# The scoring stage's node mix on TensorE in three pieces between the steps of a group

## The edit

The transposition and the mix matmuls of a node tile leave the heads of TensorE's turns. The transposition now stands behind step 1 of the odd group. The mix is cut into its two output halves, which stand behind step 0 and step 1 of the even group. ScalarE's copy of the transposed tile moves from the head of its odd turn to the head of its even turn. The matmuls and their operands are the same as before.

```diff
@@ -897,6 +897,16 @@
     return run
 
 
+def tile_behind(q, s, i, lag):
+
+    s, i = s - lag, i
+    s, i = s % RING, i + s // RING
+    if s % 2:
+        return None
+    t = 2 * i + s // 2
+    return None if isinstance(t, int) and not 0 <= t < NN else (t, s // 2, i)
+
+
 def score_edges_and_mix(nc, c, wparts, hrows, htab, mtab, attr_parts, dlrows, src, block_row, tile_row, alpha, msg, mix,
                         ksum, b_out, qtab, xntab, ytab, ss, keytab, key_rows, cuttab, cut_rows, cut, cuts_within):
 
@@ -1017,6 +1027,11 @@
                                                 hrows[:, bass.ds(blk[k], 1), :].rearrange("p o n -> p (o n)"),
                                                 start=True, stop=True)
                     last.then_inc(hdst_made, 1)
+                    turned, attended = tile_behind(q, s, i, 1), tile_behind(q, s, i, 2)
+                    if turned and k == 1:
+                        transpose_q(*turned)
+                    if attended and k < KC:
+                        attend(*attended, k)
 
             def transpose_q(t, s, i):
                 pe.wait_ge(qz_ready, t + 1)
@@ -1026,19 +1041,20 @@
                     last = nc.tensor.transpose(qT_ps[:, k, :], qz[:, s, k * P:(k + 1) * P], c.ident[:])
                 last.then_inc(qT_made, 1)
 
-            def attend(t, s, i):
-                pe.wait_ge(qT_ready, t + 1)
-                if again(t, 1):
-                    pe.wait_ge(h_ready, t)
-                for m in range(KC):
-                    for k in range(KC):
-                        nc.tensor.matmul(att_ps[:, m, :], qT[:, s, k * P:(k + 1) * P], mix[:, k, m * P:(m + 1) * P],
-                                         start=(k == 0), stop=False)
-                    last = nc.tensor.matmul(att_ps[:, m, :], c.ones[:], b_full[:, m * P:(m + 1) * P],
-                                            start=False, stop=True)
-                last.then_inc(att_made, 1)
-
-            pipeline(pe, NQ, [(1, mix_tile(transpose_q), NM), (2, mix_tile(attend), NM), (0, expand)], R)
+            def attend(t, s, i, m):
+                if m == 0:
+                    pe.wait_ge(qT_ready, t + 1)
+                    if again(t, 1):
+                        pe.wait_ge(h_ready, t)
+                for k in range(KC):
+                    nc.tensor.matmul(att_ps[:, m, :], qT[:, s, k * P:(k + 1) * P], mix[:, k, m * P:(m + 1) * P],
+                                     start=(k == 0), stop=False)
+                last = nc.tensor.matmul(att_ps[:, m, :], c.ones[:], b_full[:, m * P:(m + 1) * P],
+                                        start=False, stop=True)
+                if m == KC - 1:
+                    last.then_inc(att_made, 1)
+
+            pipeline(pe, NQ, [(0, expand), (2, lambda q, s, i: None, NM)], R)
 
         @block.scalar
         def _(act):
@@ -1098,7 +1114,7 @@
                     act.wait_ge(cut_in, 16 * 2 * HEADS)
                     nc.scalar.activation(cut[:, 1:RL], cut[:, 1:RL], ACT.Copy, accum_out=cuts_within[:])
 
-            pipeline(act, NQ, [(1, mix_tile(copy_qT), NM), (3, mix_tile(squares), NM), (0, relu), (0, keep),
+            pipeline(act, NQ, [(2, mix_tile(copy_qT), NM), (3, mix_tile(squares), NM), (0, relu), (0, keep),
                                (0, spread_s_src, NQ + 2), (0, fetch_cuts)], R, straight=NQ)
             for s in range(R):
                 act.wait_ge(rows_out[s], 16 * len(range(s, NG - EARLY, R)))
```

## What the kernel has to compute

```python
# the edge scores (graph attention)
alpha = jnp.einsum('ehd,hd->eh', h_src, a_src) + jnp.einsum('ehd,hd->eh', h_dst, a_dst)
enc = jax.nn.relu(edge_attr @ edge_W.T + edge_b).reshape(-1, H, D)
alpha = alpha + jnp.sum(enc * h_dst, axis=-1)
alpha = jnp.where(alpha >= 0, alpha, 0.2 * alpha)
...
# the node mix (linear attention), and its residual
z = 1.0 / (jnp.einsum('bnhd,bhd->bnh', q, k.sum(axis=1)) + EPS_ATTN)
out = jnp.einsum('bnhd,bhdm,bnh->bnhm', q, kv, z)
out = out.reshape(B, N, D)
return out @ w_out + b_out
...
h = x + linear_attention(rmsnorm(x, w_norm1), w_qkv, w_out, b_out)
return h + rmsnorm(h, w_norm2)
```

## The kernel as it stood

| what | value |
|---|---|
| median of 3 runs | 2947.12 us (2946.5 to 2953.04) |
| profiled execution, its time | 2950.55 us |
| profiled execution, its span | 2948.8 us |
| busy share of the span | TensorE 79%, VectorE 67%, ScalarE 32%, GpSimd 39% |
| scoring stage, first to last one-hot (L1116, 110 times) | 367.6 to 1236.9 us |
| in 1000 to 1100 us: busy | TensorE 76.72, VectorE 90.26, ScalarE 42.07, GpSimd 76.52 |
| in 1000 to 1100 us: granted TensorE clock | 0.93 of full speed |

### Profiler output for the unedited kernel

The page is one execution under the profiler, slowest core; times in us unless marked ns, Lnnn a source line. Parts: engine busy times, 40 slices in busy tenths (PEclk is TensorE's granted clock), DMA queues, the critical chain, the costliest instruction groups (busy, mean ns, idle before and its releaser), DMA issues. The chain is left out here.

```text
span 2948.8 us, 49885 instructions
## 1 busy us (share of the span) xinstructions
PE 2327.4 (79%) x10496; PEld 1656.7 (56%) x10497; DVE 1963.8 (67%) x4279; ACT 945.7 (32%) x2390; POOL 1160.4 (39%) x1086
## 2 busy tenths in 40 slices
PE   2888577786777777626999999652699999999997
PEld 1555355564555555414666666442466776677765
DVE  6445589988887998888888888684234334433343
ACT  5445244443444444423333333210111111111111
POOL 4067577777777777111111110067121111211121
PEclk9999789988998999958999999755799999999998
DMA  6779688899988888306888888586122222222221
GB/s 163 253 244 301 225 260 276 283 291 272 294 279 269 285 277 280 88 0 193 266 270 270 267 267 260 169 280 235 42 35 34 33 33 33 34 34 33 33 35 24
DMA packets 301578, 532.17 MB, mean 180 GB/s; under 512 B 48063, under 2 KB 183036, under 8 KB 288684
## 3 DMA queue, kind: packets, MB, share of 16 engines
q1 hardware_dynamic: 227596, 287.51, 31.6%
q0 software_dynamic: 58736, 135.68, 19.2%
q10 hardware_dynamic: 15152, 108.04, 9.4%
HBM read 346.81 MB, written 184.23 MB: 180 GB/s over the span
## 5 line engine op out<-in xcount | busy, mean ns | idle before, releaser
L544 POOL DMA_INDIRECT msg<-htab,big x784 | 772.6, 986 | 337.9 <-issue 236.3
L1016 PE MATMUL banks<-big,onehotT 128*128 x1760 | 521.1, 422 | 57.9 <-DVE eprod L1127 57.4
L1444 PE MATMUL banks<-msg,onehot 128*128 128x264 f32 x1760 | 463.2, 395 | 0.0
L1879 POOL DMA_INDIRECT out<-big,node x105 | 163.3, 1555 | 708.0 <-DVE big L1984 700.8
L1016 PEld LDWEIGHTS banks<-big,onehotT 128*128 128x128 f32 x1760 | 326.6, 206 | 128.1 <-issue 79.7
L1932 PE MATMUL banks<-w,big 128*128 x1680 | 381.5, 380 | 2.4 <-DVE big L1975 2.4
L1910 PE MATMUL banks<-big 128*128 x840 | 379.8, 595 | 0.4 <-issue 0.2
L1051 ACT ACTIVATE enc<-banks 128x528 f32<-128x528 f32 x440 | 268.1, 609 | 333.5 <-PE banks L1010 246.2
L1932 PEld LDWEIGHTS banks<-w,big 128*128 128x128 f32 x1680 | 320.3, 191 | 90.9 <-issue 52.4
L1127 DVE TENSOR_TENSOR eprod<-banks,enc 128x528 f32<-128x528 f32 x440 | 304.8, 704 | 94.4 <-PE banks L1016 62.8
L1444 PEld LDWEIGHTS banks<-msg,onehot 128*128 128x128 f32 x1760 | 300.7, 190 | 69.8 <-issue 0.6
(11 more groups left out here) (322 smaller groups left out, 2679.5 us busy)
## 6 DMA issues: line engine op xcount, KB each, us to landing
msg<-mtab SPq DMA_DIRECT2D x440, 264.0 KB, 3.5
mtab<-msg ACTq DMA_DIRECT2D x98, 1056.0 KB, 5.5
dl_all<-dlrows SPq DMA_DIRECT2D x110, 256.0 KB, 6.4
big<-xs SPq DMA_DIRECT2D x105, 132.5 KB, 2.1
msg<-htab,big POOLq DMA_INDIRECT x784, 4.2
big<-in_w1t SPq DMA_DIRECT2D x8, 1024.0 KB, 10.9
w<-in_w2t SPq DMA_DIRECT2D x8, 1024.0 KB, 12.1
att_cols<-attr_parts SPq DMA_DIRECT2D x330, 24.0 KB
```

Source lines behind the costliest of these rows:

```text
L544: nc.gpsimd.indirect_dma_start(msg[:, slot, k, :], None, htab, bass.IndirectOffsetOnAxis(ap=src[:, t:t + 1], axis=0)).then_inc(gathered, 16)
L1016: last = nc.tensor.matmul(hdst_ps[b][:, e, :], onehotT[:, s % 2, 2 * k + e, :], hrows[:, bass.ds(blk[k], 1), :].rearrange("p o n -> p (o n)"),
L1444: last = nc.tensor.matmul(bank(mine[k]), onehot[:, s, 2 * k + e, :], msg[:, s, 2 * k + e, :], start=False, stop=(e == 1), skip_group_check ...
```

## Forecast, written ahead of the run

The prediction took VectorE to set the pace where the change acts; a residual addition about 2.6 us later, taken as 2.4 us for each of 49 tiles, adds 118 us, giving 3065 us, range 3010 to 3105 us.

## Timing with the edit

The kernel now needs 3.7% more time.

The kernel became slower: 3055.9 us against 2946.8 us before, medians of runs on the same chip, a ratio of 1.0366 (95% interval 1.0345 to 1.0387), or 109 us more. The profiled executions have spans of 3050.1 us against 2948.8 us, 101.3 us apart. One of the four runs of the first experiment's kernel, at 7858.9 us, lies far outside the others and is left out of its ratio; what held it up is not known.

What follows compares the result with a forecast made beforehand.

Steps and rivals of the forecast that it cites:

- VectorE bounds the stage, and the mix costs nothing where it stood: VectorE sets the pace; the even group's mix, 1.34 us on TensorE, ends before VectorE reaches the residual addition.
- The residual addition would start about 2.6 us later: On VectorE, the addition needs both mix pieces, the second ending near 1056.95 behind step 1, against its start at 1054.36.
- Nothing is made up inside the pair of groups: TensorE's step 2 waits for the first product behind the late addition, so the delay stays: 127 us over 49 tiles.
- The discount: Groups without rows to keep and lower-clock stretches where TensorE limits should lose less: 2.4 us per tile, 118 us.
- The copy ahead of the relu: ScalarE's copy of the transposed tile, 0.37 us, stands ahead of the even group's first relu, moving it to about 1054.28.
- The way to the other side: Both pieces end before the residual; the freed group head saves some 45 us of VectorE waits: 2902 us, faster at 0.06.

Runs made afterwards that it cites:

- the first experiment: The changed kernel with VectorE's residual addition, and the squares and store behind it, one turn later: 3000.4 us, ratio 1.0171 to the kernel before.

## Afterwards

### Why the prediction was right

The main cause of the measured outcome: in the changed kernel the mix of a node tile ends after VectorE has come to the residual addition that needs it. VectorE sets the pace of the scoring stage, and it now stands there 126.2 us (0.0 before), 2.58 us for each of 49 tiles. The kernel went from 2946.8 to 3055.9 us. Two kernels that differ in one place alone show it, both with the mix in two pieces, the first behind step 0, and with transposition and copy where they were. With the second piece behind step 1 the kernel took 3028.7 us and VectorE waited 88.3 us at the addition; with the second piece behind step 0 as well it took 2947.6 us and VectorE waited 2.9 us there for TensorE.

VectorE's waits account for the stage in every kernel that was run, to within 10 us. The columns are the waits of VectorE ahead of the residual addition and of the products (for TensorE and ScalarE alone), and the time from the first to the last of VectorE's one-hot instructions, one of which opens each group:

| kernel | residual, us | products, us | sum | stage, us | against before: waits / stage |
|---|---|---|---|---|---|
| before | 0.0 | 75.1 | 75.1 | 869.3 | |
| after | 126.2 | 59.4 | 185.6 | 972.8 | +110.5 / +103.5 |
| after, residual addition and squares one turn later | 0.0 | 120.9 | 120.9 | 912.3 | +45.8 / +43.0 |
| only the pieces, behind steps 0 and 1 | 88.3 | 70.8 | 159.1 | 947.9 | +84.0 / +78.6 |
| both pieces behind step 0, old copy | 2.9 | 71.0 | 73.9 | 871.1 | -1.2 / +1.8 |
| only the late transposition and copy, mix whole at the head | 80.8 | 121.2 | 202.0 | 1005.6 | +126.9 / +136.3 |

The whole idle time ahead of the products is 14 to 22 us more than that in each kernel (94.4 us before, 74.0 after), nearly all of it in waits of under 0.15 us each, for which the rows name no releaser. By the whole idle time ahead of both, the differences from before are +105.8, +41.6, +79.2, -0.6 and +129.6 us, in the order of the table.

Point by point:

- VectorE bounds the stage, and the mix costs nothing where it stood. Right. Put wholly behind step 0, with the old copy, the mix again costs nothing (2947.6 us). By the Trainium skill, "Perfetto Trace Analysis", section "Optimization Strategy", one finds, within a regime, the gaps on the engine that is being optimized and the semaphore that it waits for; the trace agrees, as VectorE's gap of 126.2 us names the mix, while TensorE, with more busy time over the span (2336.8 against 1962.9 us), does not bound this stage.
- The residual addition would start about 2.6 us later: copy to its new place, piece, step 1, piece. Right in order, and in size for the usual tile: 2.41 us in the pair of groups that answers to the one it was worked out from, and 2.62 us on the mean over the 33 tiles with kept rows and full clock. That the mean over all 49 is as near, 2.58 us, is in part luck: ten tiles without kept rows waited 1.06 us, and six with the lower clock in their wait 4.87 us, and these nearly cancel.
- Nothing is made up inside the pair of groups, 127 us over 49 tiles. The waits were 126.2 us. But some was made up, so this step was wrong by 20 us: the products waited 74.0 us instead of 94.4. The waits less that are 106 us (the profiled spans differ by 101, the medians by 109), or 2.2 us per tile, where 2.4 was taken.
- The discount, from 2.6 to 2.4 us per tile, because groups without rows to keep and stretches at the lower clock should lose less. The first reason holds: the ten tiles without kept rows waited 1.06 us on the mean. The second did not show. The 12 pairs of groups at full clock in both kernels became 2.1 us longer on the mean, the 17 with the lower clock for a part in both 2.2 us. Where the low clock fell into the wait itself, it was longer: in the tile whose 3.5 us before the addition had a granted clock of 0.56 (2.4 GHz is 1.00), the two pieces and step 1 took 4.5 us from the end of the copy to the addition and not 2.8, and VectorE waited 4.64 us. So the 9 us that the discount took off brought the forecast nearer to the measured loss in part by luck: they stood in for the 20 us made up by the products, which the prediction had put at nothing.
- The copy ahead of the relu, put at 0.37 us per tile. Right in sign, too small in size: with only the mix in two pieces, transposition and copy at their old places, the kernel took 3028.7 us, so the late transposition and copy add 27 us, 0.56 us per tile. Alone they cost more than the whole change: with the mix whole at the head of the group behind the late copy the kernel took 3083.9 us, 135 us more than before. Together the parts cost 109 us and not 215, because both delay the same chain; once the copy is late, cutting the mix and putting step 0 ahead of it wins 28 us. The transposition was not moved by itself; the products of the odd groups, where it stands, waited no longer than before (65.2 us before, 55.1 in the changed kernel, 57.9 with the late transposition and copy alone).
- The way to the other side, that the freed head of the group would take away TensorE's share of the waits, some 45 us. It did not come: both pieces behind step 0 also free the head, and the time stayed within 0.1% of before, with 58.0 us of waits of the products for TensorE against 62.8. In the pair of groups before, the input of step 0's relu was made at 1053.00, and the relu began at 1053.91, behind ScalarE's copies of the source scores (1053.45 to 1054.01): its start is set by ScalarE's other work.

With the residual addition and ScalarE's squares moved one turn later the changed kernel took 3000.4 us, about half of the loss back. So the wait at the addition carries the whole loss only in the order of the changed kernel: take it away, and 52 us stay, as waits ahead of the first three products of the even groups (80.0 us, 21.8 before). The chain from the copy over the first piece, step 1 and the second piece delays these products, and so do the squares, which then stand ahead of the group's first relu; the two were not told apart.

### What to carry to other kernels

Before work is moved into an engine's gap, find the instruction that consumes its result on the engine that sets the pace, and compare times. In these runs the mix was free where it ended before its consumer's turn and held up nothing behind it, at the head of the group and behind step 0 alike. Behind a late copy the same mix at the same head was not free. A second half that stands behind a step which itself waits for another engine inherits that wait. The costs of two moves on one chain need not add up, so measure each alone before judging either.

### What the runs showed of the hardware

TensorE's clock made the same code cost nearly twice. In the kernel with the late transposition and copy alone the engine stood 3.22 us ahead of a mix, with a granted clock of 1.00. It fell in the next two microseconds (0.77 on the mean) and was at 0.50, the 1.2 GHz level, in the 2.5 us behind them: four matmuls of a destination pick took 1.97 us instead of 1.05. In the 4.5 us after that, with TensorE busy in 4.30 of them, it was back at 1.00. The mean of a mix matmul was 325 ns there against 288 ns before, and the clock over 400 to 1200 us was 0.89 against 0.92. By the Trainium skill, "TensorE: Matmul & The Clock Gate", section "What's actually happening", "the default state is throttled, and activity releases the throttle"; these rows agree, the low stretch following the idle one and ending behind work.

But idle time as a sum does not foretell the clock. In the window 400 to 1200 us TensorE was busy 609.7 us before, with a clock of 0.92; 542.8 us in the changed kernel, with 0.94; and 554.1 us with the late transposition and copy alone, with 0.89. What differs between the last two is how the idle time is cut: ahead of the mix TensorE waited for the copy 54.8 us in 38 stretches, the longest 2.6 us, in the changed kernel, and 125.9 us in 49 stretches, the longest 4.0 us, in the other. That this is what lowered the clock was not tested.
